# Second layer norm of a four-layer network by token instead of by channel, on one core

**Trace summary.** The page is one execution under the profiler, slowest core; times in us unless marked ns, Lnnn a source line. Parts: engine busy times, 40 slices in busy tenths (PEclk is TensorE's granted clock), DMA queues, the critical chain, the costliest instruction groups (busy, mean ns, idle before and its releaser), DMA issues. The chain is left out here.

```text
span 1225.8 us, 23364 instructions
## 1 busy us (share of the span) xinstructions
PE 933.8 (76%) x7952; PEld 620.3 (51%) x7952; DVE 784.8 (64%) x2141; ACT 563.8 (46%) x1436; POOL 602.1 (49%) x500
## 2 busy tenths in 40 slices
PE   4677888888888888888888888877543999999600
PEld 2344545555554555554555455554322888888400
DVE  4536756767777775676777777653422777777465
ACT  0233344453544534344354453432222888888435
POOL 0214145374563644537356364462432466666676
PEclk9988979999999897999999989996555999999855
DMA  9920001101011010101101101010001232333175
GB/s 200 176 38 36 27 10 44 34 29 39 13 43 34 26 43 9 43 23 37 37 15 43 34 26 42 1 58 6 6 8 41 78 88 87 93 99 103 43 241 175
DMA packets 48466, 68.20 MB, mean 56 GB/s; under 512 B 6390, under 2 KB 31296, under 8 KB 48288
## 3 DMA queue, kind: packets, MB, share of 16 engines
q1 hardware_dynamic: 31776, 48.40, 16.1%
q0 software_dynamic: 8192, 14.97, 3.8%
q10 hardware_dynamic: 8448, 4.20, 1.1%
HBM read 31.49 MB, written 38.01 MB: 57 GB/s over the span
## 5 line engine op out<-in xcount | busy, mean ns | idle before, releaser
L1334 POOL TENSOR_TENSOR ln_rstd<-ln_var,powers 128x4 f32<-128x4 f32 x48 | 49.0, 1021 | 275.9 <-DVE ln_var L1233 210.4
L482 POOL DMA_INDIRECT parts<-tile_out,tile_dest x128 | 137.4, 1073 | 95.6 <-issue 64.7
L1383 POOL DMA_INDIRECT slots_in<-x_rows,slot_scatter x128 | 133.0, 1039 | 50.3 <-issue 50.3
L1136 DVE COPY_PREDICATED att<-mask,wkv_banks 128x512 f32<-128x512 uint32 x112 | 81.1, 724 | 101.0 <-PE wkv_banks L757 100.9
L1340 POOL TENSOR_TENSOR mixed<-mixed,x_in 128x512 f32<-128x512 f32 x80 | 91.9, 1157 | 66.1 <-DVE mixed L1096 65.8
L436 DVE TENSOR_TENSOR act_low<-act_h,act_high 128x512 fp32r<-128x512 f32 x128 | 85.4, 688 | 54.5 <-ACT act_high L386 54.5
L757 PE MATMUL wkv_banks<-recep,key 64*64 64x64 f32 x3072 | 68.9, 229 | 34.4 <-DVE key L1126 29.3
L1334 POOL TENSOR_TENSOR rc<-rc_sq,powers 128x32 f32<-128x32 f32 x16 | 86.7, 5420 | 9.9 <-DVE rc_sq L1190 9.9
L757 PEld LDWEIGHTS wkv_banks<-recep,key 64*64 64x64 f32 x3072 | 56.0, 138 | 60.5 <-issue 58.4
L386 ACT CAST act_high<-act_h 128x512 fp32r<-128x512 f32 x128 | 76.0, 623 | 0.0
L715 PE MATMUL mix<-lora,lora_bz 128*128 128x512 f32 x128 | 73.3, 659 | 2.2 <-ACT lora L898 2.2
(11 more groups left out here) (270 smaller groups left out, 2607.4 us busy)
## 6 DMA issues: line engine op xcount, KB each, us to landing
slots_in<-empty_slot SPq DMA_DIRECT2D x8, 1040.0 KB, 21.7
tile_in<-slots_in SPq DMA_DIRECT2D x32, 260.0 KB, 2.7
parts<-no_output SPq DMA_DIRECT2D x16, 512.0 KB, 3.7
part_in<-parts SPq DMA_DIRECT2D x16, 512.0 KB, 4.6
expert_par<-experts SPq DMA_DIRECT2D x8, 514.5 KB, 4.4
x_in<-x_t SPq DMA_DIRECT2D x16, 256.0 KB, 2.6
x_res<-x_t SPq DMA_DIRECT2D x16, 256.0 KB, 2.9
out_dram<-y_out ACTq DMA_DIRECT2D x16, 256.0 KB, 2.9
```

What stands on the lines that cost most here:

```text
L482: nc.gpsimd.indirect_dma_start(parts, bass.IndirectOffsetOnAxis(ap=tile_dest[:, u, r:r + 1], axis=0), tile_out[:, b, r, :], None, bounds_c ...
L1136: v.copy_predicated(att[:, :, :, :], mask[:, step, :].unsqueeze(1).unsqueeze(1).to_broadcast([P, HEADS, SUB, 64]), by_head).then_inc(sem[" ...
L1334: return g.tensor_tensor(out, in_, powers[:, which, 0:n], ALU.pow)
L1383: g.indirect_dma_start(slots_in, bass.IndirectOffsetOnAxis(ap=slot_scatter[:, n * SUB + c:n * SUB + c + 1], axis=0), x3_rows[:, n, c, :], ...
```

**Timings so far.**

- runs: 1227.13, 1239.43, 1280.03 us
- span of the profiled execution: 1225.8 us
- TensorE busy in 300 to 500 us: 169.98 of 200 us, granted clock 0.92
- VectorE busy there: 142.69 us
- GpSimd busy there: 102.56 us
- ScalarE busy there: 87.86 us
- four squares and sums (ScalarE, `Square` with `accum_out`) in the first layer norm: 499.07 to 500.22 us

**Task.**

```python
x = _layernorm(x + attention(x))           # RWKV-6 linear attention
x = _layernorm(x + ffn(x))                 # the change is here
x = _layernorm(x + gru(x))                 # scan over the tokens
x = _layernorm(x + experts(x))             # eight experts, two per token

def ffn(x):                                # 8 small experts, inner width 32
    V = x @ Wv.T + bv
    w = softmax of the two best router scores, spread over the 8 experts
    delta = sum over e of w[:, e] * (silu(V @ W1[e].T + b1[e]) @ W2[e].T + b2[e])
    return V + delta
```

**Change tried.** The four products of the tail change sides: activations are loaded as weights and the weights stream, so that tokens come out in the partitions, in four blocks of 128. ScalarE's `Square` adds up its own output per token, VectorE scales by token, four transposes turn the result back and ScalarE copies it to `x2`. The bias of the value product is no longer added by ScalarE: it is two more rows of `c_b2` (26 for 24), with constant weights.

```diff
-            (WKV, 0, 1), (FFN, 11, 3), (WKV, 18, 2), (WKV, 1, 1), (MIX, 2, 0), (FFN, 12, 3), (WKV, 2, 1),
+            (WKV, 0, 1), (FFN, 11, 3), (WKV, 18, 2), (WKV, 1, 1), (MIX, 2, 0), (WKV, 2, 1),
             (MIX, 3, 0), (WKV, 20, 2), (WKV, 3, 1), (FFN, 13, 3), (MIX, 4, 0), (GRU, 0, 3), (GRU, 1, 3),
...
-            (MIX, 16, 1), (FFN, 11, 3), (WKV, 19, 2), (MIX, 2, 0), (WKV, 20, 2), (GRU, 0, 3), (WKV, 21, 2),
+            (MIX, 16, 1), (FFN, 11, 3), (WKV, 19, 2), (MIX, 2, 0), (WKV, 20, 2), (FFN, 13, 3), (GRU, 0, 3), (WKV, 21, 2),
...
                 if step == 11:
                     pe.wait_ge(sem["hid_ready"], 2 * j + 2)
-                    mm(ffn0[:, :], c_fv, x1[:, :], start=True, stop=False)
-                    mm(ffn0[:, :], c_b2[:, :], expert_wt[:, :], start=False, stop=False)
-                    mm(ffn0[:, :], c_w2[0], hid[:, 0, :], start=False, stop=False)
-                    mm(ffn0[:, :], c_w2[1], hid[:, 1, :], start=False, stop=True).then_inc(sem["delta_ps"], 1)
-                if step == 12:
-                    pe.wait_ge(sem["ln2_sq_ready"], j + 1)
-                    columns(ffn1, 1, ffn_sq, p("mean_col", 0, 1)).then_inc(sem["ln2_var_ps"], 1)
+                    for c in range(SUB):
+                        tok = slice(c * P, (c + 1) * P)
+                        mm(ffn0[:, tok], x1[:, tok], c_fv, start=(c == 0), stop=False, skip_group_check=True)
+                        mm(ffn0[:, tok], expert_wt[:, tok], c_b2[:, :], start=False, stop=False, skip_group_check=True)
+                        mm(ffn0[:, tok], hid[:, 0, tok], c_w2[0], start=False, stop=False, skip_group_check=True)
+                        last = mm(ffn0[:, tok], hid[:, 1, tok], c_w2[1], start=False, stop=True, skip_group_check=True)
+                    last.then_inc(sem["delta_ps"], 1)
                 if step == 13:
-                    pe.wait_ge(sem["ln2_cen_ready"], j + 1)
-                    pe.wait_ge(sem["ln2_rstd_ready"], j + 1)
-                    broadcast(ffn0, ln2_rstd, 1).then_inc(sem["ln2_bc_ps"], 1)
+                    pe.wait_ge(sem["x2_rows_ready"], j + 1)
+                    for c in range(SUB):
+                        last = pe.transpose(ffn0[:, c * P:(c + 1) * P], x2_rows[:, c * P:(c + 1) * P], p("ident"))
+                    last.then_inc(sem["x2_ps"], 1)
...
                 if step == 11:
                     act.wait_ge(sem["delta_ps"], j + 1)
-                    f(ffn_sq[:, :], ffn0[:, :], ACT.Square, bias=c_bv).then_inc(sem["ln2_sq_ready"], 1)
-                    f(ffn_cen[:, :], ffn0[:, :], ACT.Identity, bias=c_bv).then_inc(sem["ln2_cen_ready"], 1)
+                    for c in range(SUB):
+                        ins = f(ffn_sq[:, c * P:(c + 1) * P], ffn0[:, c * P:(c + 1) * P], ACT.Square, scale=float(P) ** -0.5, accum_out=ln2_ms[:, c:c + 1])
+                    ins.then_inc(sem["ln2_ms_ready"], 1)
+                if step == 13:
+                    act.wait_ge(sem["x2_ps"], j + 1)
+                    act.wait_ge(sem["gru_y_ready"], j)
+                    f(x2[:, :], ffn0[:, :], ACT.Copy).then_inc(sem["x2_ready"], 1)
...
                 if step == 12:
-                    dve.wait_ge(sem["ln2_var_ps"], j + 1)
-                    ts(ln2_var[:, :], ffn1[:, 0:SUB], EPS, None, ALU.add).then_inc(sem["ln2_var_ready"], 1)
+                    dve.wait_ge(sem["ln2_ms_ready"], j + 1)
+                    ts(ln2_var[:, :], ln2_ms[:, :], EPS, None, ALU.add).then_inc(sem["ln2_var_ready"], 1)
                 if step == 13:
-                    dve.wait_ge(sem["ln2_bc_ps"], j + 1)
-                    dve.wait_ge(sem["gru_y_ready"], j)
-                    tt(x2[:, :], ffn_cen[:, :], ffn0[:, :], ALU.mult).then_inc(sem["x2_ready"], 1)
+                    dve.wait_ge(sem["ln2_rstd_ready"], j + 1)
+                    rstd = ln2_rstd[:, :].unsqueeze(2).to_broadcast([P, SUB, P])
+                    tt(x2_rows[:, :].rearrange("p (c n) -> p c n", c=SUB), ffn0[:, :].rearrange("p (c n) -> p c n", c=SUB), rstd, ALU.mult).then_inc(sem["x2_rows_ready"], 1)
```

More of the change, by code:

```diff
@@ L55 @@
 ROW = P + 2
+BIAS_ROWS = 3 * E0 + 2
 KT = HID // P
@@ L96, in build_network @@
         centre_exact, spread_exact = exact[:, 0:P], [exact[0:3 * E0, (1 + n) * P:(2 + n) * P] for n in range(2)]
-        c_b2 = sb("c_b2", [3 * E0, P], F32R)
-        c_b2_high, c_b2_half = sb("c_b2_high", [3 * E0, P], F32R), sb("c_b2_half", [3 * E0, P])
+        bias_cols, bias_low = sb("bias_cols", [P, BIAS_ROWS]), sb("bias_low", [BIAS_ROWS, 1])
+        c_b2 = sb("c_b2", [BIAS_ROWS, P], F32R)
+        c_b2_high, c_b2_half = sb("c_b2_high", [BIAS_ROWS, P], F32R), sb("c_b2_half", [BIAS_ROWS, P])
         small = sb("small", [P, 64])
-        half_beta, c_bv = small[:, 0:1], small[:, 1:2]
+        half_beta = small[:, 0:1]
         half_b1, half_bz, half_bh, double_bh = small[:, 2:4], small[:, 4:5], small[:, 5:6], small[:, 6:7]
@@ L165, in build_network @@
         expert_w_high = sb("expert_w_high", [P, SUB, E0], F32R)
-        expert_w3 = sb("expert_w3", [P, SUB, 3 * E0])
-        expert_wt = sb("expert_wt", [3 * E0, T], F32R)
+        expert_w3 = sb("expert_w3", [P, SUB, BIAS_ROWS])
+        expert_wt = sb("expert_wt", [BIAS_ROWS, T], F32R)
         tanh_h = sb("tanh_h", [P, 2, T])
@@ L171, in build_network @@
         ffn_sq = sb("ffn_sq", [P, T])
-        ffn_cen = sb("ffn_cen", [P, T])
-        ln2_var, ln2_rstd = sb("ln2_var", [P, SUB]), sb("ln2_rstd", [P, SUB])
+        x2_rows = sb("x2_rows", [P, T])
+        ln2_ms, ln2_var, ln2_rstd = sb("ln2_ms", [P, SUB]), sb("ln2_var", [P, SUB]), sb("ln2_rstd", [P, SUB])
         x2 = sb("x2", [P, T])
@@ L217, in build_network @@
         sem = sems(
-            "passed params_in masks_in zeroed_slots zeroed_parts cleared alpha_tanh setup_dve setup_pe setup_done"
+            "passed params_in masks_in zeroed_slots zeroed_parts cleared alpha_tanh setup_dve bias_cols_ready setup_pe setup_done"
             " x_in_loaded dx_ready x_mixed_ready lora_ps lora_ready miu_ps mixed_part mixed_ready"
@@ L227, in build_network @@
             " val_ps val_ready router_ps proto_sq_ready router_step norm_sq_ready norm_ready rc_sq_ready rc_rstd_ready ffn_score_ready gru_score_ready pick_step gap_ready lead_ready"
-            " expert_w_ready wt_ps wt_ready h_ps h_read silu_ready spread_ps hid_ready delta_ps ln2_sq_ready ln2_cen_ready"
-            " ln2_var_ps ln2_var_ready ln2_rstd_ready ln2_bc_ps x2_ready"
+            " expert_w_ready wt_ps wt_ready h_ps h_read silu_ready spread_ps hid_ready delta_ps ln2_ms_ready"
+            " ln2_var_ready ln2_rstd_ready x2_rows_ready x2_ps x2_ready"
             " z_ps t_ps z_read t_read gru_step keep_ready hidden_ready gru_y_ready g_out_ps ln3_ms_ready ln3_var_ready ln3_rstd_ready logits_ps normed_ready"
@@ L675, in columns @@
                 return last
[L677 to L684, removed]
             pe.wait_ge(sem["params_in"], 16)
@@ L692, in _ @@
                 mm(mix0[:, (2 + n) * P:(3 + n) * P], p("f_w2", n * P, (n + 1) * P), p("centre"), start=True, stop=True)
-            mm(mix1[0:3 * E0, 0:P], p("f_b2"), p("centre"), start=True, stop=True)
             mm(mix1[:, 2 * P:2 * P + E1], p("centre"), p("e_router"), start=True, stop=True)
-            mm(mix1[:, P:P + 1], p("centre"), p("f_bv"), start=True, stop=True).then_inc(sem["setup_pe"], 1)
+            pe.wait_ge(sem["bias_cols_ready"], 1)
+            mm(mix1[0:BIAS_ROWS, 0:P], bias_cols[:, :], p("centre"), start=True, stop=True).then_inc(sem["setup_pe"], 1)
             def mix(step, j):
@@ L841, in ffn @@
                     for c in range(SUB):
-                        last = pe.transpose(ffn1[0:3 * E0, c * P:(c + 1) * P], expert_w3[:, c, :], p("ident"))
+                        last = pe.transpose(ffn1[0:BIAS_ROWS, c * P:(c + 1) * P], expert_w3[:, c, :], p("ident"))
                     last.then_inc(sem["wt_ps"], 1)
@@ L847, in ffn @@
                     for n, ps in enumerate((ffn0, ffn1)):
-                        mm(ps[:, :], spread_exact[n], expert_wt[:, :],
+                        mm(ps[:, :], spread_exact[n], expert_wt[0:3 * E0, :],
                            start=True, stop=True).then_inc(sem["spread_ps"], 1)
@@ L974, in ffn @@
                     act.wait_ge(sem["wt_ps"], j + 1)
-                    f(expert_wt[:, :], ffn1[0:3 * E0, :], ACT.Copy).then_inc(sem["wt_ready"], 1)
+                    f(expert_wt[:, :], ffn1[0:BIAS_ROWS, :], ACT.Copy).then_inc(sem["wt_ready"], 1)
                 if step == 11:
                     act.wait_ge(sem["delta_ps"], j + 1)
-                    f(ffn_sq[:, :], ffn0[:, :], ACT.Square, bias=c_bv).then_inc(sem["ln2_sq_ready"], 1)
-                    f(ffn_cen[:, :], ffn0[:, :], ACT.Identity, bias=c_bv).then_inc(sem["ln2_cen_ready"], 1)
+                    for c in range(SUB):
[5 more added lines that the diff above has]
+                    f(x2[:, :], ffn0[:, :], ACT.Copy).then_inc(sem["x2_ready"], 1)
             def gru(step, j):
@@ L1045, in _ @@
```

(11 more changed lines are left out.)

**Predicted.** The bound was where TensorE and VectorE wait for each other in sixteen turns: plus 1.3 to 1.6 us a turn, about 23 us, setup under 2 us more; likeliest 1259 us, range 1234 to 1288.

**Effect.** Slower: a run takes 6.7% more time than it did.

| | before | changed |
|---|---|---|
| runs | 6, 1227.13 to 1280.03 us | 6, 1295.47 to 1365.19 us |
| median | 1236.12 us | 1345.07 us |
| profiled span | 1225.8 us | 1363.4 us |
| mean granted clock of TensorE | 0.890 | 0.808 |

By the medians the changed kernel is 8.8% longer. The ratio is 1.0673, 95% interval 1.0488 to 1.0858.

A forecast was written before the change was run, and what follows sets the result against it.

The forecast's parts named there:

- Its 23 us: Sixteen turns of the row pipeline, each 1.3 to 1.6 us longer as all engines move together: about 23 us.
- its count of TensorE's new idle time: Feed-forward tail: TensorE idle from about 499.6 until VectorE's multiplication ends near 502.2, where it ran broadcast and mixing product.
- The products' form: Tail products: twelve of the sixteen short ones cost about 3 x 1.06 us, three of 512 columns about 3 x 1.02.
- the rest: What the tail's products cost beyond the twelve short ones against three of 512 columns; claimed small, no figure given.
- The turned order: Feed-forward tail: VectorE's multiplication now precedes TensorE's step, delaying the GRU product and VectorE's mixing step; plus 1.3 to 1.6 us a turn.
- VectorE's wait for the delayed mixing product: Behind the multiplication: VectorE's mixing step, which ran at 502.10, waits for the second mixing product until about 503.7.
- The removed one-column products: Four tail products on TensorE, 0.95 us a turn; only 0.2 expected on the path, since the next mixing product waits for tanh.

**Why the prediction was wrong.**

The prediction expected 1259 us (1234 to 1288); the kernel took 1345 us, and 1295 in its shortest run. It had the direction and one of the causes. Its 23 us on the median of 1239 make 1262 rather than 1259, which changes nothing below.

**Main cause: TensorE's clock.** The change adds a wait of 2.4 us a turn in front of the transposes to two old ones of about 1.9. Behind such waits TensorE often runs at the lower of its two levels for a while: products that take 1.0 to 1.1 us took 1.8 to 1.9 behind the new wait, at a granted clock of 0.57. Where the low level reached the sixteen products they took 8.08 us instead of 4.57. Filling the three waits with products whose results nothing reads took the changed kernel from 1295.2 to 1247.0 us by the fastest runs, and from 1358.5 to 1255.1 by the medians; before took 1216.2 and 1231.4 on that chip. So filled waits give back 48 of 79 us by the fastest and 103 of 127 by the medians. The new wait has a price of its own in this: with only the two old waits filled, turns took mostly 54.3 to 54.6 us, and with the new one filled as well 52.2 or 53.1. The share of the clock is an upper figure, because before has low stretches too: its mean clock from 160 to 760 us was 0.94, and with the waits filled it was 0.98.

The Trainium skill says on its page "TensorE: Matmul & The Clock Gate", section "Why this matters for your kernels", that idle gaps between bursts of matmuls send TensorE back to the lower clock. The trace agrees in kind, 0.57 behind a wait of 2.38 us; the page speaks of longer gaps than this one, and here the measurement decides.

The step of the prediction that failed most is its count of TensorE's new idle time: it took it once, as a delay, and priced everything behind it at the full clock. The warning stood in the profile before: its row stage had a clock of 0.94, and in two of 13 turns the four products ran at half clock, as here, where the first takes 2.07 us instead of 1.13:

```profile
485.13 2.07 PE L852 MATMUL ffn<-x,folded 128*128 128x512 f32 x2
```

**The products' form was called even; it costs 1.27 us a turn.** The prediction set 3 x 1.06 us for twelve short products against 3 x 1.02 for three wide ones and called the rest small. The rest was the bias product with its 24 (now 26) rows: one of 512 columns spans 0.42 us (332.50 to 332.92), while the sixteen short products, each with a weight load of its own, take 4.57 us against 3.30 for the four wide ones. If the twelve full ones take 3.0 us, at about 1.0 us for four, 1.6 are left for the four of the bias. This split is an estimate by subtraction. With the sixteen products alone in the old kernel, a turn at full clock was 51.05 us instead of 49.79. The Trainium skill says on the page "TensorE: Matmul & The Clock Gate", section "LDWEIGHTS (loading the stationary operand)", that a load's time depends on the columns of the weights and not on the rows. The trace agrees: 181 ns for a load of 26 rows, 190 for one of 128 in the old broadcast.

**The turned order was right in kind and a little high.** The multiplication by VectorE now comes ahead of TensorE's step. The wait of TensorE for it (about 2.5 us forecast, 2.4 measured) came, and so did VectorE's wait for the delayed mixing product behind it (1.61 us). With all waits filled and the clock at 1.00, the GRU product starts 9.53 us after the second lora product instead of 8.47, VectorE's mixing step 9.67 instead of 8.34, and the next turn 25.18 instead of 24.01: the order costs 1.17 us a turn where 1.3 to 1.6 were forecast. Most of it goes by VectorE's mixing step, as the prediction had it, and not by the GRU product. With the transposes put behind the mixing product, the GRU product was as late as ever (9.54 us), the mixing step was on time (7.98), and the next turn came 24.33 us after the second lora product, 0.85 us sooner. The removed one-column products gave about 0.2 us on the path, as expected: with all waits filled the first mixing product starts 2.20 us after the second lora product (339.87 to 342.07), before it was 2.36.

Together 1.27 + 1.17 are the 2.44 us that a turn of the changed kernel is longer at full clock. Sixteen turns of that are 39 us, where 23 were forecast; with the waits filled the program was 31 us over before by the fastest runs and 24 by the medians, less than 39 as before has low stretches of its own. Whether before gains from filled waits was not tried.

**No single part is the cause by itself.** With the transposes behind the mixing product the kernel took 1287 us, with the four wide products put back 1274, with the sixteen products alone in the old kernel 1264, where before took 1264 by the median and 1209 at its fastest. In one profile of each, the products of the tail met the low clock in 2 of 13 turns of before, in 4 with the sixteen products alone, in 6 with the wide products put back, in 5 with the transposes moved, and in 10 and 3 in two profiles of the changed kernel. Why a run of the changed kernel falls into turns of 54 us or of 58 to 63 stays open: no run controlled where in the waits the clock falls.

**What to carry to other kernels.**

Price a new wait of the engine that sets the pace twice: as a delay, and as a chance that TensorE's clock falls behind it; read the granted clock by stretch before a sum is made at full speed. A step that swaps "TensorE, then VectorE" for "VectorE, then TensorE" needs a new place in TensorE's order, or something useful to do in the gap. A product of few rows that is cheap once can cost more when it is cut into four with a weight load each, so do not leave it in a rest that is called small.

**What was not expected of the hardware.**

More work made the program faster: about 5 us a turn of unread products took 48 us off the fastest run and 103 off the median, and the mean granted clock from 160 to 760 us was 0.98 with them, 0.94 before the change and 0.88 in the faster profile of the changed kernel. Waits as short as 1.9 us were followed by a low clock in some turns and not in others: a product of 512 columns took 1.97 us behind a wait of 1.93 in the changed kernel, and 1.12 us behind one of 1.94 with the transposes moved. With the three waits filled, a wait of 1.87 us for VectorE's scaled key still stood in the turn that is shown, whose clock was 1.00. A low stretch need not cost time: in the turn of before that is shown, a product at 318.43 took 1.92 us where others of its line took 1.02, and yet 20.36 us lie between the turn's first product and those of the tail, as many as in a turn at a clock of 1.00 with the sixteen products alone (368.55 to 388.91).
